# A two-layer graph kernel: edge counts in batches of 500, projections in even halves inside the graph attention, and linear attention with a bfloat16 spread

### Which function is being tuned?

```python
# layer 0, graph part
h = x @ W
al, ar = h @ a_l, h @ a_r
e = exp(-leaky_relu(al[src] + ar[dst], negative_slope=0.1))
rowsum = segment_sum(e, src, num_segments=N)
h_prime = segment_sum(e[:, None] * h[dst], src, num_segments=N) / (rowsum[:, None] + 1e-5)
out = elu(h_prime)

# layer 1, graph part (with a self loop for every node; 4 heads of 64)
msg = xl[src] + xr[dst]
e = einsum('ehd,hd->eh', where(msg > 0, msg, 0.2 * msg), att)
p = exp(e - segment_max(e, dst, num_segments=n)[dst])
alpha = p / (segment_sum(p, dst, num_segments=n)[dst] + 1e-16)
out = segment_sum(alpha[..., None] * xl[src], dst, num_segments=n) @ W_up

# layer 1, mixer (16 heads of 64)
q, k, v = x @ W_qkv
q, k = elu(q) + 1, elu(k) + 1
kv = einsum('bhnd,bhne->bhde', k, v)
z = 1 / (einsum('bhnd,bhd->bhn', q, k.sum(axis=2)) + 1e-6)
out = einsum('bhnd,bhde->bhne', q, kv) * z[..., None] @ W_proj + b_proj
```

### What was edited?

In layer 0, a batch of edges is 500 long instead of 1000, the count banks are two sets of three used in turn, the ten tiles are written out instead of looped, the exponential is taken from two ScalarE results and a minimum, a column of ones in front of h (`tokH`) gives the row sums, and the product of each tile's weights with a matrix of ones is gone. In the graph attention the projections are 16 units a chunk, each in two halves of which one stands before and one after the wait for the scores; VectorE evacuates them; the matmuls that zero the gather banks write 4 columns. At the end of that stage the loads of the first three k and v tiles and of part of q are issued. The linear attention spreads the inverse sums in bfloat16 as three stacked parts, uses three sets of banks, and writes its result over q.

```diff
-SUB = 8
+SUB = 4
...
-HB = SUB // 2
+DH = D + 1
...
                                 if t == NT - 1:
...
                 def _(dve):
...
+            ohs = stage1[0:P, :].bitcast(F16)[:, 0:SUB * N].rearrange("p (q n) -> p q n", q=SUB)
...
+            falls = [(stage2[0:P, 256:256 + N], stage3[0:P, N:2 * N]),
+                     (more[0:P, 2 * NB * SUB:2 * NB * SUB + N], stage4[0:P, N:2 * N])]
...
+            counts = lambda d: [bank[3 * (d % 2) + ch][0:P, 0:w] for ch, (a, w) in enumerate(FCH)]
...
-                    with dve.Fori(0, NT) as d:
+                    for i, slope in enumerate((1.0, 0.1)):
+                        last = nc.vector.tensor_scalar(minus_ar[i], ar, -slope, None, ALU.mult)
...
+                    def weighted(d):
+
+                        e1, e2 = falls[d % 2]
+                        dve.wait_ge(s_ez, d + 1)
+                        st.link(nc.vector.tensor_tensor(e1, e1, e2, ALU.min))
+                        dve.wait_ge(s_c, d + 1)
+                        for (a, w), count in zip(FCH, counts(d)):
+                            m = nc.vector.tensor_tensor(emat[:, d, a:a + w], count, e1[:, a:a + w], ALU.mult)
+                        m.then_inc(s_free, 1)
...
+                    for d in range(NT):
                         lo, cnt, base = batches(dve, d)
-                        st = Steps(dve, s_own, d, 1)
-                        dve.wait_ge(s_free, d + 2)
-                        st.link(nc.vector.tensor_scalar(z, alb, ar[:, ds(d, 1)], None, ALU.add))
-                        nc.vector.scalar_tensor_tensor(out=z, in0=z, scalar=0.1, in1=z, op0=ALU.mult,
-                                                       op1=ALU.max).then_inc(s_z, 1)
...
-                                if q % HB == 0:
-                                    nc.vector.tensor_tensor(
-                                        ohd[:, q:q + HB, :],
-                                        iota16[:, ds(d * P, P)].rearrange("p (o n) -> p o n", o=1).to_broadcast([P, HB, P]),
-                                        dst_f[:, ds(j, HB)].rearrange("p (q o) -> p q o", o=1).to_broadcast([P, HB, P]),
-                                        ALU.is_equal)
-                                nc.vector.tensor_scalar(ohs[:, q % HB, :], iota16[:], src_f[:, ds(j, 1)], None,
+                                nc.vector.tensor_scalar(ohd[:, q, :], iota16[:, d * P:(d + 1) * P], dst_f[:, ds(j, 1)],
+                                                        None, ALU.is_equal)
+                                nc.vector.tensor_scalar(ohs[:, q, :], iota16[:], src_f[:, ds(j, 1)], None,
                                                         ALU.is_equal).then_inc(s_oh, 1)
-                        dve.wait_ge(s_ez, d + 1)
-                        dve.wait_ge(s_c, d + 1)
-                        for ch, (a, w) in enumerate(FCH):
-                            m = nc.vector.tensor_tensor(emat[:, ds(d, 1), a:a + w].rearrange("p o n -> p (o n)"),
-                                                        bank[ch][0:P, 0:w], z[:, a:a + w], ALU.mult)
-                        m.then_inc(s_free, 1)
+                        if d:
+                            weighted(d - 1)
+                    weighted(NT - 1)
...
-                    with act.Fori(0, NT) as d:
-                        act.wait_ge(s_z, d + 1)
-                        nc.scalar.activation(z, z, ACT.Exp, scale=-1.0).then_inc(s_ez, 1)
+                    act.wait_ge(s_dg, 2)
+                    act.wait_ge(s_alb, 3)
+                    for d in range(NT):
+                        if d >= 2:
+                            act.wait_ge(s_free, d - 1)
+                        for i, slope in enumerate((1.0, 0.1)):
+                            last = nc.scalar.activation(falls[d % 2][i], alb, ACT.Exp, bias=minus_ar[i][:, d:d + 1],
+                                                        scale=-slope)
...
-                    pe.sem_inc(s_used, HB)
...
-                    with pe.Fori(0, NT) as d:
+                    pe.sem_inc(s_used, SUB)
+                    for d in range(NT):
                         lo, cnt, base = batches(pe, d)
-                        pe.wait_ge(s_free, d + 2)
-                        for ch, (a, w) in enumerate(FCH):
-                            nc.tensor.matmul(bank[ch][0:P, 0:w], zero16, iota16[:, a:a + w], start=True, stop=False,
+                        if d == 1:
+                            pe.wait_ge(s_alb, 3)
+                        if d >= 2:
+                            pe.wait_ge(s_free, d - 1)
+                        for (a, w), count in zip(FCH, counts(d)):
...
-                                for ch, (a, w) in enumerate(FCH):
-                                    m = nc.tensor.matmul(bank[ch][0:P, 0:w], ohd[:, q, :], ohs[:, q % HB, a:a + w],
+                                for (a, w), count in zip(FCH, counts(d)):
+                                    m = nc.tensor.matmul(count, ohd[:, q, :], ohs[:, q, a:a + w],
...
-                        pe.wait_ge(s_free, d + 3)
-                        for ch, (a, w) in enumerate(FCH):
-                            nc.tensor.matmul(bank[5 + ch][0:P, 0:w], ones[0:P, 0:P],
-                                             emat[:, ds(d, 1), a:a + w].rearrange("p o n -> p (o n)"), start=False,
-                                             stop=False, skip_group_check=True)
-                    for ch, (a, w) in enumerate(FCH):
-                        nc.tensor.matmul(bank[5 + ch][0:P, 0:w], zero16, iota16[:, a:a + w], start=False, stop=True,
...
+                            if u >= 4:
+                                pe.wait_ge(s_free, u - 3)
                             for d in range(NT):
-                                m = nc.tensor.matmul(bank[u % 4][0:P, 0:CW], emat[:, d, t * P:(t + 1) * P],
-                                                     tokB[:, d, ds((cc * 2 + u // NT) * CW, CW)],
+                                m = nc.tensor.matmul(bank[u % 4][0:P, 0:width], emat[:, d, t * P:(t + 1) * P],
+                                                     tokH[:, d, first:first + width],
                                                      start=(d == 0), stop=(d == NT - 1))
                             m.then_inc(s_mm, 1)
...
-                    for ch, (a, w) in enumerate(FCH):
-                        last = nc.vector.tensor_tensor(
-                            low[:, a:a + w].rearrange("p (t n) -> p t n", n=P),
-                            bank[5 + ch][0:P, 0:w].rearrange("p (t n) -> p t n", n=P),
-                            ident[0:P, 0:P].rearrange("p (o n) -> p o n", o=1).to_broadcast([P, w // P, P]), ALU.mult)
-                    st.link(last)
-                    st.link(nc.vector.tensor_reduce(rs, low[:, 0:N].rearrange("p (t n) -> p t n", n=P), AX.X, ALU.add))
-                    st.link(nc.vector.tensor_scalar(rs, rs, 1e-5, None, ALU.add))
-                    st.link(nc.vector.reciprocal(rs, rs))
-                    nc.vector.sem_inc(s_rr, 1)
...
+                    for t in range(NT):
+                        dve.wait_ge(s_mm, t + 1)
+                        st.link(nc.vector.tensor_scalar(rs[:, t:t + 1], bank[t % 4][0:P, 0:1], 1e-5, None, ALU.add))
+                        nc.vector.reciprocal(rs[:, t:t + 1], rs[:, t:t + 1]).then_inc(s_rr, 1)
...
+        ZW = 96
+        QE_P = 5
...
+        def load_kv(sp, t):
+
+            in_parts(sp, kt[t % 3], KS[t * P:(t + 1) * P, :], s_kk[t % 3])
+            in_parts(sp, vt[t % 3][:, :, 0:128], VS[t * P:(t + 1) * P, :].rearrange("p (k n) -> p k n", k=KD),
+                     s_vv[t % 3])
...
+            kv = at_feat[:, rest:rest + KD * 128].rearrange("p (k n) -> p k n", k=KD)
...
+            qt = featB
...
+            split = stage3[0:ZW, 0:N // 2].bitcast(BF16)
+            spread = stage3[0:ZW, 640:640 + D // 2].bitcast(BF16)
...
+            wide, ctx_of = [bank[i] for i in (3, 5, 7)], [bank[i] for i in (4, 6, 0)]
...
-                    for t in range(NT):
-                        if t >= 3:
-                            sp.wait_ge(s_k, t - 2)
-                        elif t == 0:
-                            sp.wait_ge(s_one, 3)
-                        in_parts(sp, kt[t % 3], KS[t * P:(t + 1) * P, :], s_kk[t % 3])
-                        in_parts(sp, vt[t % 3][:, :, 0:128], VS[t * P:(t + 1) * P, :].rearrange("p (k n) -> p k n", k=KD),
-                                 s_vv[t % 3])
-                        if t == 2:
-                            for ch, (a, wd) in enumerate(RCH):
-                                sp.dma_start(qt[:, :, a:a + wd], QS[:, :, a:a + wd]).then_inc(s_q, 16)
-                    sp.wait_ge(s_q, 48)
+                    for t in range(3, NT):
+                        sp.wait_ge(s_k, t - 2)
+                        load_kv(sp, t)
+                        if t == 5:
+                            sp.dma_start(featB[:, 0:QE_P, :], QS[:, 0:QE_P, :]).then_inc(s_q, 16)
+                    sp.wait_ge(s_q, 32)
...
```

(155 more changed lines are left out.)

180 lines of the change are left out of this document (74 added, 106 removed).

### What did one profiled run look like?

The page is one execution under the profiler, slowest core; times in us unless marked ns, Lnnn a source line. Parts: engine busy times, 40 slices in busy tenths (PEclk is TensorE's granted clock), DMA queues, the critical chain, the costliest instruction groups (busy, mean ns, idle before and its releaser), DMA issues. The chain is left out here.

```text
span 3862.0 us, 52744 instructions
## 1 busy us (share of the span) xinstructions
PE 3044.9 (79%) x16042; PEld 2455.3 (64%) x16043; DVE 1832.6 (47%) x2900; ACT 821.5 (21%) x1573; POOL 485.6 (13%) x470
## 2 busy tenths in 40 slices
PE   3988889699998768069992748888888888599677
PEld 2865558599887746056671637777777777429645
DVE  3078861244445333832224356666666665123443
ACT  1100001222222021011220223333343343011111
POOL 0000000000000000000102044444443332000000
PEclk9999999899998979558996769999999999659878
DMA  4000012101114101244844153343332322703011
GB/s 143 29 15 0 0 27 54 37 23 47 47 47 134 43 11 41 65 133 154 297 169 130 55 105 102 82 102 77 79 86 70 79 75 61 169 13 74 11 33 59
DMA packets 212025, 287.24 MB, mean 74 GB/s; under 512 B 45375, under 2 KB 172076, under 8 KB 211058
## 3 DMA queue, kind: packets, MB, share of 16 engines
q1 hardware_dynamic: 152462, 194.42, 17.8%
q0 software_dynamic: 54320, 71.87, 7.0%
q10 hardware_dynamic: 5040, 18.35, 1.2%
HBM read 218.33 MB, written 64.60 MB: 73 GB/s over the span
## 5 line engine op out<-in xcount | busy, mean ns | idle before, releaser
L2133 POOL DMA_INDIRECT bigB<-XL,edge_ix x320 | 407.1, 1272 | 146.2 <-issue 73.1
L570 PE MATMUL banks<-ident,stage 125*128 125x125 f32 x400 | 84.9, 385 | 321.4 <-DVEq L532 312.3
L580 PE MATMUL banks<-stage_r,featA_r 128*125 128x256 f32 x960 | 272.0, 283 | 21.4 <-DVE bigB_r L1287 13.1
L570 PEld LDWEIGHTS banks<-ident,stage 125*128 125x128 f32 x400 | 68.6, 202 | 337.8 <-issue 302.8
L1680 POOL DMA_INDIRECT featA<-XN,tok_i x35 | 33.1, 944 | 1967.0 <-POOLq L1463 1725.1
L2173 PE MATMUL banks<-bigB,bigC 125*128 x960 | 240.6, 393 | 49.2 <-ACT bigC L2258 29.7
L580 PE MATMUL banks<-stage_r,bigB_r 128*125 128x256 f32 x960 | 271.9, 283 | 0.0
L734 PE MATMUL banks<-stage 125*125 125x500 f16 (+1 forms) x1176 | 235.6, 350 | 14.1 <-DVE stage L693 9.0
L580 PE MATMUL banks<-ring_r,featA_r 128*125 128x256 f32 (+1 forms) x800 | 246.6, 308 | 0.0
L2173 PEld LDWEIGHTS banks<-bigB,bigC 125*128 125x128 f32 x960 | 179.1, 190 | 93.8 <-issue 64.3
L734 PEld LDWEIGHTS banks<-stage 125*125 125x125 f16 x1176 | 147.8, 139 | 102.4 <-DVE stage L693 47.6
(11 more groups left out here) (396 smaller groups left out, 6512.7 us busy)
## 6 DMA issues: line engine op xcount, KB each, us to landing
bigC<-in_L_ffn_W SPq DMA_DIRECT2D x32, 1024.0 KB, 10.6
YS<-featA ACTq DMA_DIRECT2D x35, 512.0 KB, 4.9
bigC<-DR SPq DMA_DIRECT2D x80, 125.0 KB, 3.1
XN<-stage SPq DMA_DIRECT2D x20, 448.0 KB
ring<-in_L_mix_W_qkv SPq DMA_DIRECT2D x8, 1024.0 KB, 8.1
bigB<-XL,edge_ix POOLq DMA_INDIRECT x320, 4.0
KS<-bigC SPq DMA_DIRECT2D x40, 125.0 KB
VS<-bigC SPq DMA_DIRECT2D x40, 125.0 KB
```

Of the source, the lines that this page charges most:

```text
L570: m = nc.tensor.transpose(bank[2 * i + k // 4][:, (k % 4) * P:(k % 4 + 1) * P], y[:, i, k * 128:(k + 1) * 128], ident[0:P, 0:P])
L580: m = nc.tensor.matmul(out_, a, b, start=(i == 0), stop=(i == len(todo) - 1))
L2133: nc.gpsimd.indirect_dma_start(out=xg[:, (k * 4 + g) * XW:(k * 4 + g + 1) * XW], out_offset=None, in_=XL, in_offset=bass.IndirectOffsetOnA ...
```

### How long did it take before?

| | before |
|---|---|
| median of 3 runs | 3828.19 us (3823.75 to 3861.47) |
| the profiled execution: its own time, its span | 3863.69 us, 3862.0 us |
| TensorE (matmul), busy | 3044.9 us, 79% |
| VectorE, busy | 1832.6 us, 47% |
| ScalarE, busy | 821.5 us, 21% |
| GpSimd, busy | 485.6 us, 13% |
| granted TensorE clock from 289.65 to 579.30 us, three stretches | 0.96, 0.95, 0.93 |
| granted TensorE clock from 3282.70 to 3379.20 us, and on to 3475.80 us | 0.70, 0.58 |

### What did the forecast say?

Stages run one after another, so their gains add; VectorE paces the edge counts while TensorE waits. Terms 50 + 5 + 8 + 35 + 38 + 20 - 6 = 150 us gave 3678, stated as 3685 us, range 3635 to 3745.

### Faster or slower?

The edit saved 3.3% of the run time.

| | before | after |
|---|---|---|
| median | 3825.97 us (4 runs, 3821.38 to 3861.47) | 3711.03 us (4 runs, 3706.48 to 3712.91) |
| ratio | | 0.9669, 95% interval 0.9617 to 0.9721 |
| the traced execution: time, span | 3863.69 us, 3862.0 us | 3712.91 us, 3711.2 us |
| TensorE / VectorE / ScalarE busy | 3044.9 / 1832.6 / 821.5 us | 2926.9 / 1849.2 / 790.0 us |

The change makes the kernel 3.3% faster, 115 us between the medians. The two spans differ by 151 us.

The account below looks back on a forecast made before the run.

Parts of the forecast that it names:

- the early loads: Linear attention: loads of three of ten tiles and three eighths of q start a stage earlier, 20 us less.
- ten tile boundaries: Edge counts: two bank sets and late weighting leave 2 us of about 7 us per boundary, 50 us for ten.
- shorter batches: Edge counts: 392 one-hots become 356, 22 us at 0.60 us each, of which 5 us were counted.
- the aggregation's earlier start: After the edge counts: the aggregation begins some 8 us earlier.
- the separate small comparisons: Edge counts: ten per batch pair take back most of the 22 us from fewer one-hots.
- the one-pass spread: Linear attention: the spread goes from a four-pass to a one-pass product, saving three quarters of its time, 30 us.
- a third bank set: Linear attention: the third bank set and a less starved clock together add 8 us of gain.
- 4-column zeroing products: Graph attention: 160 products carry 4 columns instead of 512, 50.1 us busy before; part of a 35 us gain.
- half projection units: Graph attention: half a unit fills the 73.6 us wait for scores in 64 of 80 steps; part of 35 us.
- the steps without a unit: Graph attention: 16 of 80 steps are left with no unit to fill the wait for scores.
- the longer VectorE chain: Graph attention: VectorE takes over 64 evacuations; with the empty steps, the adverse case adds 2 us in each of 80 steps.
- The two extra barriers and the split of the inverses: Costs of the change: 3 us for two extra barriers and 3 us for splitting the inverses, 6 us together.

Follow-up runs that it names:

- second trace of before: The kernel before, no edit, run and traced once more; the traced execution took 3853.09 us.

### Why was the prediction right in its direction and range, and wrong in its terms?

It said 3685 us, 3635 to 3745, from a sum of 150 us of gain of which a little was held back. Measured: 3711.03 us, 115 us less than before. So the time lies inside the range, but the sum behind it was 35 us too large, and two of its terms missed in opposite directions.

**Main cause of the outcome.** The edge counts: 330.6 us fell to 264.7 us. With only this part of the change the kernel took 3760.51 us where before took 3829.21 us, 69 of the 115 us. The rest is the second layer's graph attention (some 20 us), the 24 output pieces of the linear attention (14 us in an execution at full clock) and the early loads (10 to 15 us), each shown by a kernel with or without it.

**The edge counts: the right sum from three wrong terms.** Forecast were 50 us for ten tile boundaries, 5 us for shorter batches, and 8 us for the aggregation's earlier start, 63 us together; 66 were measured. That the sum came out is luck.
- Boundaries: the step that they would shrink from 7 us to 2 failed. They shrank from 7.2 to 3.7 us (the first of them to 2.5 us), 33 us for the nine between tiles. The forecast let the second bank set hide all of TensorE's part and forgot that VectorE, which sets the pace, still does 3 us of weighting between two tiles, 1.46 us for the minimum and 1.59 us for the products.
- Batches: the step that the separate small comparisons would take back most of the gain failed. With the shorter batches and the separate comparisons alone the stage fell from 330.6 to 308.4 us, 22 us; in the whole change this term is some 18 us. A small comparison takes VectorE 0.16 us from start to start (391.56, 392.02, 392.18 us in that kernel's trace: one-hot, comparison, one-hot), so four take some 0.64 us, where the joint comparison of four took 0.59 us. The Trainium skill, "VectorE: DVE Perf Modes", section "The perf-mode tier table (the rule you actually need)", lists a 2x rate for the two-tensor form and a 4x rate for the one-tensor form on 16-bit data. The trace agrees with that order and shows more than a factor of two here: from start to start, the joint two-tensor comparison of 500 elements took 0.59 us, the one-hot of 1250 elements 0.46 us.
- Start and end: first comparison 12.6 us into the stage before (228.2 to 240.8 us), 2.6 us after (230.9 to 233.4 us); from the last one-hot to the aggregation's first product 11.8 us before, 6.4 us after. Together 15 us. The forecast had named only the second, at 8 us where 5.4 were measured, and not the 10 us at the stage's own start. The kernel's own start costs 2.6 us more, with tables for 80 batches where there were 40; the kernel with the shorter batches alone starts 2.4 us later too.

**The 24 output pieces: the clock was read from an execution that is not the usual one.** The forecast took 30 us for the one-pass spread and 8 for a third bank set from rows at a granted clock of 0.58. In kernels that keep the old products the stretch takes 77.7 us in three traces, at a clock of 0.53 in the mean, of executions of 3850 to 3864 us, and 44.0 us in the two traces where the clock stays at 1.00. With the new products it takes 30.0 to 30.2 us in three traces. So the term is 14 us at full clock and 48 us where the clock falls; the forecast of 38 lies between and is right for neither. With the new products alone, the kernel took 3806.44 us where before took 3827.39 us, 21 us. Of the 7 us beyond 14, 3 are due to the long executions: the 13 short ones of those 19 have a median of 3824.40 us. The other 4 are not located. This mis-sized term is the largest part of why 3685 us was too low.

**The graph attention: right direction, half the size.** Forecast were 35 us from 4-column zeroing products and from half projection units that fill the wait for the scores. The traces show 23 us (1016.8 to 993.8 us), and 18 us against a second trace of before (1011.5 us). The wait for scores fell from 73.6 to 48.1 us and the zeroing products lost 30.7 us of busy time, but the idle time in front of the zeroing products rose by 12.9 us, and VectorE carries 30 us more. TensorE's busy time fell by 19.6 us (854.75 to 835.18) and its idle time by only 3.4 us (162.0 to 158.6). What the half units fill at the scores comes back in front of other products: 12.9 us at the zeroing, 9.6 us at the gathering products behind it (16.2 to 25.8 us) and 4.0 us at the transposes that wait for ScalarE (1.6 to 5.6 us). That the steps without a unit and the longer VectorE chain are the reason is argued, not shown. So the step that failed is the size: the filled wait was counted without what it opens elsewhere. That the zeroing product may be 4 columns wide rests on what the Trainium skill, "PSUM — Partial Sum Buffer", section "The four PSUM rules", states: the first product of a group clears the written-marks of the whole bank, not only of the columns it writes. No trace shows the marks; what the trace shows is the price of a product, 191 ns against 395 ns in the mean. With this part alone the stage took 984.8 us and the kernel 3801.35 us, 28 us less than before; in after the stage is 9 us longer. The early loads are not the reason: without them the stage was 994.3 us. In the stage of after TensorE stood at its lower clock for 122 us, with this part alone for 101 us; whether that is cause or consequence of its longer idle time (158.6 against 152.2 us) stays open.

**The early loads: mechanism right, size too large.** Forecast 20 us from starting the loads of three of ten k and v tiles in the stage before; measured 10 to 15. With the loads moved back the kernel took 3725.62 us, 14.6 us more, and the stretch to the first copy of the sums 61.3 us in place of 51.1 us. In the traces of kernels without early loads this stretch is 61.2 to 66.5 us long, and the forecast had only the longest, 66.5 us, to go by. The loads of the other seven tiles still start in the stage itself, each when the products of the tile three before it are through, and TensorE waits 19.7 us for v tiles in after (34.4 us with the loads moved back).

**The two extra barriers and the split of the inverses** were put at 6 us together. The stages that hold the barriers grew by 1.3 and 0.2 us, and the first of them by 1.7 us without its barrier too (in the kernel with the shorter batches alone). The stretch that holds the inverses went from 19.1 to 18.8 us: the work in front of the first output piece did not get longer, because TensorE starts once the first stretch's inverses are ready. VectorE's first piece, though, starts 7.8 us after TensorE's first product instead of 3.4 us (3294.0 and 3286.2 us; 3393.6 and 3390.2 us), because VectorE first finishes the inverses of the other two stretches. These 4.4 us lie inside the 30.2 us.

Put together for an execution at full clock: 66 + 20 + 14 + 10 - 2.6 = 107 us. 115 were measured between the medians, and the long executions of before explain little of the rest: its 23 short ones have a median of 3824.40 us, 113 us above after. Some 3 us are the stretch from the first mixer to the routing, which took 831.8 to 832.0 us in three traces with the new edge counts and 834.6 to 840.8 us in the other five. The rest is not located. Nor do the parts add up between medians: each alone, edge counts, graph attention and new output products gave 69, 28 and 21 us, and the early loads 15, 133 us together against 115. Of that surplus of 18 us, 9 are the graph attention's; the other half is not taken apart.

### What carries over to other kernels?

A span is one execution. Where it lies a per cent above the median, find the stretch that is longer before a gain is priced from it: here 34 of 36 us lay in one stretch of 78 us, and the granted clock's row, at 0.58 there, pointed at it. And when a second buffer set is to hide a boundary, ask which engine sets the pace on both sides of it: the boundary keeps all of that engine's own work, 3 us of 7 here.

Terms that cancel can make a sum look understood. The kernel with the shorter batches alone showed 22 us where 5 had been forecast, and the boundaries' rows 33 us where 50 had been.

### What did the runs show of the hardware?

TensorE's clock fell to its lower level, 1.2 GHz, while TensorE was busy almost without a gap, and stayed there. In the 24 output pieces with the old products it was granted in full for the first 5.2 us and at 0.50 for the other 73.1 us, of which TensorE was busy for 71.95. The 19 us of products with 16-column stationary operands before it had run at full clock. In other executions the same instructions kept 2.4 GHz throughout (43.07 of 44.70 us busy, clock 1.00). Every second product of the stretch used a stationary operand of only 16 rows (the spread).

The same traces hold two stretches, in the routing and the expert part, that the change doesn't touch and that were busy without a gap at a granted clock of 0.50 from their first to their last product, in all eight traces: 160 products with 128 rows but only 16 moving columns (33.8 us), and 40 products with a stationary operand of 16 rows (34.5 us). Some 6 us after the latter, in products with 128 rows, the clock rose to 1.00. In the second trace of before, the products with 16 rows and a stretch after the rise:

```profile
1730.20:1764.20 34.00, 34.00 (x41) 12.57 (x40) 13.14 (x19) 0.00 (x0) 1.94 (x3) 0.50 0.17 61
1770.20:1790.00 19.80, 19.28 (x85) 13.85 (x85) 3.55 (x7) 4.28 (x9) 1.87 (x2) 1.00 0.34 107
```

With 96 rows in bfloat16, and 96-column products before it, none of three traces and none of 18 executions showed the long form, though the clock fell for 6.8 us in each of the three traces, after a beginning in which TensorE was busy for only 3.1 of 6.4 us (in after). So few rows go with the lower clock in two places, in one of them in every trace. That they are what lets it fall in the pieces is supported by this and not isolated: no run changed the rows alone, and the new form also changes the type, the number of passes and the idle share. What decides between the two forms for the same instructions stays open as well.

The Trainium skill, "TensorE: Matmul & The Clock Gate", section "What's actually happening", says that the clock gate is set by how busy TensorE has been recently. The traces don't agree with that as long as busy means time with a product in flight (34.5 of 34.5 us at 0.50); the measurement decides.
